# Cross attention: the value projection leaves PSUM through ScalarE without its bias, and the bias goes once through the output matrix

## The chip, the cores and the metric

The kernel runs on one core of a Trainium2 chip. The metric is the device time of one execution in microseconds (us). Three timed runs of the kernel before gave 1253.43, 1254.29 and 1262.91 us; the median is 1254.29 us. One further execution was taken with the hardware profiler on; it took 1261.19 us.

Engine names as the profile has them: PE is TensorE (PEld its weight loads), DVE is VectorE, ACT is ScalarE, POOL is GpSimd, SP is the engine that issues most transfers.

## What is computed

A pre-norm decoder block: self attention with a relative position bias, a cross attention sub-block, and a mixture of experts. The change lies in the first attention of the cross sub-block, which has 8 batches of 256 queries, 1601 context rows of 128 numbers, and 16 heads of 8 numbers. Cut to what matters:

```python
q = _split_heads(x @ qw + qb)
k = _split_heads(ctx @ kw + kb)
v = _split_heads(ctx @ vw + vb)                # vb is cv_b
scores = jnp.einsum('bqhd,bkhd->bhqk', q, k) / np.sqrt(D // H)
probs = jax.nn.softmax(scores + mask, axis=-1)
out = jnp.einsum('bhqk,bkhd->bqhd', probs, v)
...
h = out @ w + b                                # w, b are co_w, co_b
h = h + residual
```

The weights of one softmax row add up to one, so `cv_b` can be left out of `v` and added behind it as `cv_b @ co_w + co_b`.

## The kernel before

All of the cross attention is in `phase_cross`. Its loop, `cross_steps`, has one **step** for each batch and pair of heads: 8 batches of 8 pairs, 64 steps. A step is named here by its pair, p = 0 to 7. The order of work in a step is a list that `cross_plan(p)` writes, and every engine walks the same list and takes from it what is its own; nothing is scheduled at run time. In each step:

- TensorE makes 16 score pieces for the row maxima (`grain`, L1385), which VectorE reduces one by one out of four PSUM banks of their own (`maxima`, L1606). VectorE then joins and negates them (L1613), GpSimd splits them in three bf16 parts, TensorE turns them (`max_rows`, "m", L1434), and ScalarE places them beside the queries (`place_maxima`, L1533).
- TensorE makes the scores again with the keys on the partitions (`scores`, "s", L1403), 13 tiles of up to 128 keys by 512 columns; ScalarE takes the exponential of each (`exponentials`, L1525). In the trace the outputs of L1525 are called PT or XT, by where the buffer lies.
- TensorE multiplies the exponentials with the values VP (`values`, L1423) in three bursts, behind j = 3, 7 and 12 of the 13 places j of the list, and ScalarE copies the result out (L1542).

VP holds for each key tile and head 8 values and a one, so that the sum of the exponentials comes out of the same product.

Each step also carries a piece of the next batch's preparation, put in at places j = 5 and j = 10 of the list: p = 0 and 1 turn the context (T), p = 2 and 3 make keys (K, L1460, taken by ScalarE in L1554), and **p = 4 and 5 make values (V)**. A V piece is four tiles of 128 context rows times the weights in `make_values` (L1467), one PSUM bank, and is taken by VectorE in `take_values` (L1646): one addition of the bias row `cv_b` for each tile, four for a piece. A batch has four pieces, the last with one tile of 65 rows, so 13 additions. In the trace the bias rows lie in a tile called LATE.

The pieces T, K and V share three PSUM banks (the **ring**) with "s" and "m". They are dealt out in the order of the list: whoever is next on TensorE waits in `take_bank` until the bank's last user but two has been read. At j = 5 the list reads s, V, s, s, m; so m takes V's bank and waits for V's reader. The V at j = 10 is followed by two "s" and then a burst of `values`, ahead of the next use of its bank.

The values of the first batch are made ahead of the loop. At the end of the phase GpSimd adds `co_b` to the residual Y, L1752.

Of the kernel before, what the change touches and what calls it, by code (L numbers as in the profile page):

```python
# [1217 lines left out]
def cross_plan(p):  # L1218
# [8 lines left out]
    for j in range(T):  # L1227
# [4 lines left out]
        if j in (5, 10) and rounds:  # L1232
            plan.append(rounds[j // 10])
        if j == 1 and p < 3:
            plan.append((("e", "r", "c")[p], 0, 0))
# [21 lines left out]
def cross_steps(actions):  # L1257

    for step in range(-2, B * PAIRS + 1):
        b, p = divmod(step, PAIRS)  # L1260
        for what, i, ahead in cross_plan(p):
# [8 lines left out]
            elif what == "e":  # L1270
                if b == B:
                    actions[what](b - 1, i)
            elif 0 <= step + ahead < B * PAIRS:
                actions[what](step + ahead, i)


def cross_ring():

    turns = [(what, 0, i) for what in "TKV" for i in range(4)]
    cross_steps({what: lambda unit, i, what=what: turns.append((what, unit, i)) for what in "smceTKV"})  # L1280
# [3 lines left out]
def phase_cross(k):  # L1284
# [22 lines left out]
    with ExitStack() as st:  # L1307
# [14 lines left out]
        KPARTS = k.sb("KPARTS", [128, 3, N], BF16, stack=st)  # L1322
        KF0 = OT[:, 0:4, :].rearrange("p (c j) n -> p c (j n)", c=2)
# [3 lines left out]
        def sem(n):  # L1327
            return k.sem(n, st)
# [10 lines left out]
        v_made, v_taken = sem("v_made"), sem("v_taken")  # L1339
        k_first, q_made, q_taken, q_stored = sem("k_first"), sem("q_made"), sem("q_taken"), sem("q_stored")  # L1340
# [9 lines left out]
        def _(pe):  # L1350

            def take_bank(what, unit, i):

                n = turn[what, unit, i]
                if n >= 3:
# [5 lines left out]
                    elif old in "ce":  # L1361
                        pe.wait_ge(sums_done, a + 1)
                    elif old == "T":
# [107 lines left out]
            prepare = {"T": turn_context, "K": make_keys, "V": make_values}  # L1471
# [39 lines left out]
            for i in range(4):  # L1511
                make_values(0, i)
            cross_steps({"s": scores, "h": last_tile, "g": grain, "v": values, "m": max_rows, "c": batch_values,
                         "e": last_values, "T": turn_context, "K": make_keys, "V": make_values})

        @block.scalar
        def _(act):
# [48 lines left out]

            def take_normed(g):
# [20 lines left out]
            for g in range(2, 4):  # L1588
                take_normed(g)
                take_queries(g)  # L1590
            act.wait_ge(q_stored, 32 * 4)
            act.wait_ge(k_first, 6)
            act.wait_ge(k_rest, 6)
            cross_steps({"s": exponentials, "m": place_maxima, "o": read_sums, "T": take_turned, "K": take_keys})

        @block.vector
        def _(v):
# [41 lines left out]
            def take_values(b, i):  # L1639
                bank = bank_of("V", b, i)  # L1640
                v.wait_ge(v_made, 4 * b + i + 1)
                if i == 0 and b >= 2:
                    v.wait_ge(pv_done, NV * PAIRS * (b - 1))
                for j, t in enumerate(fours[i]):
                    m = rows[t]
                    last = nc.vector.tensor_tensor(VP[b % 2][0:m, t, :, 0:HD],  # L1646
                                                   bank[0:m, 128 * j:128 * (j + 1)].rearrange("p (h d) -> p h d", h=H),
# [935 lines left out]
```

## Time and profile before

| | |
|---|---|
| median of three runs | 1254.29 us |
| the profiled execution | 1261.19 us |
| its span, first to last instruction | 1259.3 us |
| mean granted TensorE clock in it | 0.929 of full speed |
| the loop of 64 steps | about 244 to 869 us of the span |
| a step that prepares nothing (p = 6 or 7) | 8.78 us |
| a step with two V pieces: p = 4, p = 5 | 10.72 us, 10.08 us |

The length of a step is read from the starts of two consecutive ScalarE copies of L1542, of which there is one in each step. TensorE's time in the loop is read from the order of its instructions and from the waits that stand beside them in brackets: idle time ahead of an instruction, and what ended it. "x8" in a line of the timeline is eight merged instructions. TensorE's weight loads run ahead of its products, so an idle time in PEld is no idle time of PE.

### The profile page before, as it was taken

The numbers are of one execution on the slowest core, as the hardware profiler recorded it, in microseconds if no ns is written. First come the engines' busy times: TensorE is split into PE (matmuls) and PEld (weight loads), VectorE is DVE, ScalarE is ACT, GpSimd is POOL, SyncE is SP. The second block draws the span as 40 slices with busy tenths as digits, with TensorE's granted clock in tenths as the row PEclk, the third lists the DMA queues.
The fourth block names the chain that finished last, engine by engine and source line by source line (L and its number), as shares of the span: only waits on it lengthen the run. The fifth ranks groups of instructions, "written<-read, shape, count | busy, mean of one in ns | idle before, by whom it ended". The sixth has DMA issues, their size and how long they took to land. (4 is left out here: it accounts for less than half of the span.)

```text
span 1259.3 us, 32719 instructions
## 1 busy us (share of the span) xinstructions
PE 1061.4 (84%) x11548; PEld 571.8 (45%) x11548; DVE 987.4 (78%) x2786; ACT 858.6 (68%) x1759; POOL 407.2 (32%) x838
## 2 busy tenths in 40 slices
PE   5899984799999999999999999996678879349993
PEld 2444433244444444444444444443334436338882
DVE  7577855688889888898888988993779967766664
ACT  3488862187888878888788887885379955325553
POOL 4222113223050230512305133002533425636661
PEclk8799997699999999999999999999879989669997
DMA  7932215613324133231332303100462031201113
GB/s 192 206 76 60 48 42 131 164 48 90 81 52 114 34 92 79 60 106 34 96 75 67 99 8 98 48 2 8 116 137 69 14 113 50 84 13 45 48 47 115
DMA packets 90178, 96.35 MB, mean 77 GB/s; under 512 B 18569, under 2 KB 76337, under 8 KB 90018
## 3 DMA queue, kind: packets, MB, share of 16 engines
q1 hardware_dynamic: 85922, 87.96, 28.0%
q0 software_dynamic: 2496, 5.12, 1.5%
q8 instruction: 95, 1.56, 0.5%
q10 hardware_dynamic: 1600, 1.18, 0.3%
q14 instruction: 65, 0.53, 0.2%
HBM read 67.62 MB, written 27.82 MB: 76 GB/s over the span
## 5 line engine op out<-in xcount | busy, mean ns | idle before, releaser
L1606 DVE TENSOR_REDUCE MG<-bank 128x1 f32<-128x401 f32 (+1 forms) x1024 | 515.4, 566 | 71.1 <-PE bank L1385 69.5
L1525 ACT ACTIVATE PT<-bank 128x512 f32<-128x512 f32 (+1 forms) x624 | 334.4, 598 | 52.5 <-PE bank L1403 52.0
L1403 PE MATMUL bank<-QP,KP 54*128 54x256 bf16 (+1 forms) x1664 | 253.0, 273 | 10.8 <-ACT PT L1525 1.4
L1385 PE MATMUL bank<-KP,QP 54*128 54x401 bf16 (+1 forms) x1024 | 236.2, 343 | 11.5 <-DMA KP<-ctx_k_parts 6.6
L1423 PE MATMUL bank<-PT,VP 128*9 128x256 f32 (+1 forms) x2688 | 197.2, 366 | 0.8 <-ACT XT L1525 0.8
L1696 POOL TENSOR_TENSOR MP<-MN,ZERO 128x4 bf16<-128x4 f32 x128 | 26.6, 208 | 417.8 <-DVE MN L1613 412.8
L1403 PEld LDWEIGHTS bank<-QP,KP 54*128 54x128 bf16 (+1 forms) x1664 | 111.6, 96 | 100.8 <-ACT PT L1525 24.3
L1385 PEld LDWEIGHTS bank<-KP,QP 54*128 54x128 bf16 x1024 | 75.5, 94 | 121.6 <-DVE MG L1606 97.9
L1525 ACT ACTIVATE XT<-bank 128x512 f32<-128x512 f32 (+1 forms) x208 | 117.1, 599 | 19.6 <-PE bank L1403 19.3
L1030 PE MATMUL bank<-QP,KP 51*128 51x256 bf16 x512 | 96.4, 281 | 22.1 <-ACT QP L959 8.8
L1423 PEld LDWEIGHTS bank<-PT,VP 128*9 128x9 f32 (+1 forms) x2688 | 76.1, 90 | 57.8 <-issue 20.8
L997 PE MATMUL bank<-KP,QP 51*128 51x256 bf16 x512 | 96.5, 285 | 5.4 <-DVE MG L1136 1.6
L1136 DVE CUSTOM_DVE_ANT_0 JUNK<-bank,UQ 128x256 bf16<-128x256 f32 x256 | 92.1, 420 | 0.0
L1423 PE MATMUL bank<-XT,VP 128*9 128x256 f32 (+1 forms) x896 | 90.6, 365 | 0.0
L1142 DVE TENSOR_REDUCE MN<-bank 128x2 f32<-128x512 f32 x128 | 80.9, 682 | 3.2 <-POOL MP L1204 1.2
L1096 ACT ACTIVATE XT<-bank 128x512 f32<-128x512 f32 x128 | 74.3, 602 | 10.1 <-PE bank L1030 9.4
L1187 POOL TENSOR_TENSOR MP<-MN,ZERO 128x8 bf16<-128x8 f32 x128 | 26.6, 208 | 160.9 <-DVE MN L1149 100.0
L959 ACT COPY QP<-bank 3x512 bf16<-3x512 bf16 x96 | 55.2, 575 | 30.2 <-PE bank L1066 29.8
L1030 PEld LDWEIGHTS bank<-QP,KP 51*128 51x128 bf16 x512 | 33.1, 95 | 92.1 <-issue 49.0
L2268 PE MATMUL bank<-WUP,XP 128*128 x234 | 64.1, 409 | 2.7 <-DVE XP L2437 2.7
L1696 POOL TENSOR_TENSOR KPARTS<-XT,ZERO 128x401 bf16<-128x401 f32 (+1 forms) x56 | 47.7, 852 | 40.1 <-ACT XT L1554 37.9
L1533 ACT COPY QP<-bank 3x256 bf16<-3x256 bf16 x128 | 45.3, 354 | 20.9 <-PE bank L1434 20.2
(287 smaller groups left out, 1850.8 us busy)
## 6 DMA issues: line engine op xcount, KB each, us to landing
KP<-ctx_k_parts SPq DMA_DIRECT2D x128, 100.1 KB
ctx_k_parts<-KPARTS SPq DMA_DIRECT2D x16, 600.4 KB
KP<-ctx_k_parts SPq DMA_DIRECT2D x128, 50.0 KB
CN<-in_ctx SPq DMA_DIRECT2D x8, 768.0 KB
RAW<-in_w_gate_up SPq DMA_DIRECT2D x8, 512.0 KB, 3.7
QP<-q_parts SPq DMA_DIRECT2D x20, 192.0 KB
ctx_k_parts<-KPARTS SPq DMA_DIRECT2D x16, 200.1 KB
UQ<-bias_table SPq DMA_DIRECT2D x4, 768.0 KB, 6.4
```

The costliest lines, as they stand in the source:

```text
L997: last = nc.tensor.matmul(bank[:, S * qt:S * (qt + 1)], k.QP[rows, p, a:a + 128], k.KP[rows, p, b * S:(b + 1) * S], start=True, stop=True)
L1030: last = nc.tensor.matmul(bank[:, S * t:S * (t + 1)], k.KP[half(s), p, a:a + 128], k.QP[half(s), p, b * S:(b + 1) * S], start=not bias, st ...
L1096: nc.scalar.activation(PT[n % 8], SCORE[n % 3][:, :], ACT.Exp).then_inc(exp_done, 1)
L1136: last = nc.vector.tensor_tensor_reduce(out=JUNK[:, 2 * (n % 2) + q, :], in0=bank[:, S * q:S * (q + 1)], in1=k.UQ[:, 2 * p + s, 128 * q:12 ...
L1142: nc.vector.tensor_reduce(MN[:, u % 3, j, s, :], bank[:, :].rearrange("p (q n) -> p q n", q=QT), AX.X, ALU.max, negate=True).then_inc(grai ...
L1385: nc.tensor.matmul(GRAIN[n % NG][:, 0:w], k.QP[half, p, b * S + 128 * qt:b * S + 128 * (qt + 1)], k.KP[half, p, a:a + w], start=True, stop ...
L1403: return nc.tensor.matmul(bank[0:rows[t], S * at:S * (at + 1)], k.KP[half, p, 128 * t:128 * t + rows[t]], k.QP[half, p, b * S:(b + 1) * S] ...
L1423: last = nc.tensor.matmul(k.PO[32 * c:32 * c + HD + 1, q:q + w], VP[b % 2][0:rows[t], t, 2 * p + s, :], PT[(T * g + n) % NP][0:rows[t], S ...
L1525: nc.scalar.activation(PT[n % NP][0:rows[t], :], bank_of("s", g, t)[0:rows[t], :], ACT.Exp).then_inc(exp_done, 1)
L1606: nc.vector.tensor_reduce(MG[:, g % 4, 2 * s + qt, chunk:chunk + 1], GRAIN[n % NG][:, 0:w], AX.X, ALU.max).then_inc(m_read, 1)
L1696: return nc.gpsimd.tensor_tensor(out, x, ZERO[:, :].broadcast_to(list(x.shape)), ALU.add)
L2268: last = nc.tensor.matmul(bank[j % 2], XP[:, j % 2, a, :], WUP[:, bass.ds(e, 1), b, n0:n0 + FF].rearrange("p a n -> p (a n)"), start=(n == ...
```

## The change

- ScalarE takes the V pieces instead of VectorE. One copy moves a whole piece, four tiles, without the bias. `take_values` sits on ScalarE's list at the same places, behind the exponentials that stand ahead of it.
- Ahead of the loop, ScalarE copies the first batch's four pieces behind its work on the queries.
- Once, in the first batch, the bias takes its own way: at j = 3 of p = 4 TensorE turns the row `cv_b` ("R"), ScalarE copies it to a new tile BV, at j = 3 of p = 5 TensorE multiplies it with `co_w` ("W"), and VectorE adds the result to the row `co_b` in place. R and W take a bank of the ring each, by the same rule.
- GpSimd's addition of `co_b` at the end waits for that row.

```diff
@@ cross_plan
         if j in (5, 10) and rounds:
             plan.append(rounds[j // 10])
+        if j == 3 and p in (4, 5):
+            plan.append(("RW"[p - 4], 0, 0))
@@ cross_steps
+            elif what in "RW":
+                if b == 0:
+                    actions[what](0, i)
@@ tensor: take_bank, new actions
+                    elif old == "R":
+                        pe.wait_ge(row_read, 1)
+                    elif old == "W":
+                        pe.wait_ge(row_added, 1)
...
+            def turn_row(b, i):
+                pe.wait_ge(late_in, 48)
+                nc.tensor.transpose(take_bank("R", b, i)[:, 0:128], k.ROWS[:, ROW["cv_b"], :],
+                                    k.ID[:, :]).then_inc(row_turned, 1)
+
+            def project_row(b, i):
+                pe.wait_ge(row_read, 1)
+                nc.tensor.matmul(take_bank("W", b, i)[:, 0:128], BV[:, :], k.WVO[:, WQ["C"] + 1, :],
+                                 start=True, stop=True).then_inc(row_made, 1)
@@ scalar
+            def take_values(b, i):
+                bank = bank_of("V", b, i)
+                act.wait_ge(v_made, 4 * b + i + 1)
+                if i == 0 and b >= 2:
+                    act.wait_ge(pv_done, NV * PAIRS * (b - 1))
+                m, n = rows[fours[i][-1]], len(fours[i])
+                nc.scalar.copy(VP[b % 2][0:m, 4 * i:4 * i + n, :, 0:HD],
+                               bank[0:m, 0:128 * n].rearrange("p (t h d) -> p t h d", t=n, h=H)).then_inc(v_taken, 1)
+
+            def read_row(b, i):
+                act.wait_ge(row_turned, 1)
+                nc.scalar.copy(BV[:, :], bank_of("R", b, i)[:, 0:128]).then_inc(row_read, 1)
...
+            act.wait_ge(vp_set, 2)
+            for i in range(4):
+                take_values(0, i)
             act.wait_ge(q_stored, 32 * 4)
@@ vector
-            def take_values(b, i):
-                bank = bank_of("V", b, i)
-                v.wait_ge(v_made, 4 * b + i + 1)
-                if i == 0 and b >= 2:
-                    v.wait_ge(pv_done, NV * PAIRS * (b - 1))
-                for j, t in enumerate(fours[i]):
-                    m = rows[t]
-                    last = nc.vector.tensor_tensor(VP[b % 2][0:m, t, :, 0:HD],
-                                                   bank[0:m, 128 * j:128 * (j + 1)].rearrange("p (h d) -> p h d", h=H),
-                                                   k.ROWS[0:m, ROW["cv_b"], :].rearrange("p (h d) -> p h d", h=H),
-                                                   ALU.add)
-                last.then_inc(v_taken, 1)
+            def add_row(b, i):
+                v.wait_ge(row_made, 1)
+                row = k.ROWS[:, ROW["co_b"], :]
+                nc.vector.tensor_tensor(row, bank_of("W", b, i)[:, 0:128], row, ALU.add).then_inc(row_added, 1)
...
-            v.wait_ge(vp_set, 2)
             v.wait_ge(late_in, 48)
-            for i in range(4):
-                take_values(0, i)
@@ gpsimd
-            pl.wait_ge(late_in, 48)
+            pl.wait_ge(row_added, 1)
```

Three places show what that does to the order on each engine. Line numbers of the changed kernel are higher: L1525 became L1546, L1533 became L1554, L1542 became L1563, L1606 became L1644, L1613 became L1651, L1403 became L1414, L1385 became L1396, and L1423 became L1434.

ScalarE in the step p = 4 of the first batch, from one copy of OT to the next, before:

```order
L1542 COPY OT<-bank 128x256
L1525 ACTIVATE XT<-bank 128x512
L1525 ACTIVATE PT<-bank 128x512 x6
L1525 ACTIVATE XT<-bank 128x512
L1533 COPY QP<-bank 3x256 x2
L1525 ACTIVATE XT<-bank 128x512
L1525 ACTIVATE PT<-bank 65x512
L1525 ACTIVATE PT<-bank 128x512 x3
L1542 COPY OT<-bank 128x256
```

and after, where L1594 is the copy of a V piece into VP and L1599 the copy of the turned row into BV:

```order
L1546 ACTIVATE XT<-bank 128x512
L1546 ACTIVATE PT<-bank 128x512 x3
L1599 COPY BV<-bank 128x128
L1546 ACTIVATE PT<-bank 128x512 x2
L1594 COPY VP_116<-bank 128x64x8
L1546 ACTIVATE PT<-bank 128x512
L1546 ACTIVATE XT<-bank 128x512
L1554 COPY QP<-bank 3x256 x2
L1546 ACTIVATE XT<-bank 128x512
L1546 ACTIVATE PT<-bank 65x512
L1546 ACTIVATE PT<-bank 128x512
L1594 COPY VP_116<-bank 128x64x8
```

The two V copies stand among the exponentials, the first with two exponentials between it and the placing of the maxima (QP); the copy of the row is there in this one step.

VectorE in the steps p = 4 and p = 5 of the first batch, before:

```order
L1606 TENSOR_REDUCE MG<-bank 128x1 x7
L1646 TENSOR_TENSOR VP_116<-bank,LATE 128x16x8 x4
L1606 TENSOR_REDUCE MG<-bank 128x1 x6
L1646 TENSOR_TENSOR VP_116<-bank,LATE 128x16x8 x4
L1606 TENSOR_REDUCE MG<-bank 128x1 x3
L1613 TENSOR_REDUCE MN<-MG 128x4
L1606 TENSOR_REDUCE MG<-bank 128x1 x7
L1646 TENSOR_TENSOR VP_116<-bank,LATE 128x16x8 x4
L1606 TENSOR_REDUCE MG<-bank 128x1 x6
L1646 TENSOR_TENSOR VP_116<-bank,LATE 65x16x8
L1606 TENSOR_REDUCE MG<-bank 128x1 x3
L1613 TENSOR_REDUCE MN<-MG 128x4
```

and after, where L1680 adds the product of the bias to the row `co_b`:

```order
L1644 TENSOR_REDUCE MG<-bank 128x1 x16
L1651 TENSOR_REDUCE MN<-MG 128x4
L1644 TENSOR_REDUCE MG<-bank 128x1 x4
L1680 TENSOR_TENSOR LATE<-bank,LATE 128x128
L1644 TENSOR_REDUCE MG<-bank 128x1 x12
L1651 TENSOR_REDUCE MN<-MG 128x4
```

All 13 additions of a batch are gone from between the reductions; one addition is new, in this batch alone.

TensorE in the step p = 5 of the first batch, around the first burst of `values`, before:

```order
L1403 MATMUL bank<-QP,KP 128x256 x2
L1385 MATMUL bank<-KP,QP 128x401
L1403 MATMUL bank<-QP,KP 128x256 x2
L1423 MATMUL bank<-PT,VP_115 9x256 x8
L1385 MATMUL bank<-KP,QP 128x401 x2
```

and after, where L1489 is the bias times the output matrix:

```order
L1414 MATMUL bank<-QP,KP 128x256 x2
L1396 MATMUL bank<-KP,QP 128x401
L1414 MATMUL bank<-QP,KP 128x256 x2
L1489 MATMUL bank<-WVO,BV 128x128
L1434 MATMUL bank<-PT,VP_115 9x256 x8
L1396 MATMUL bank<-KP,QP 128x401 x2
```

One product is put in ahead of the burst; the turn of the row stands at the same place one step earlier, and nothing else of TensorE's order moves.

## Rows read from the trace of the kernel before

**Rows 1.** The page, busy time and share of the span of each engine.

```profile
PE 1061.4 (84%) x11548; PEld 571.8 (45%) x11548; DVE 987.4 (78%) x2786; ACT 858.6 (68%) x1759; POOL 407.2 (32%) x838
```

**Rows 2.** The page, costliest groups: busy, mean ns of one | idle before.

```profile
L1606 DVE TENSOR_REDUCE MG<-bank 128x1 f32<-128x401 f32 (+1 forms) x1024 | 515.4, 566 | 71.1 <-PE bank L1385 69.5
...
L1646 DVE TENSOR_TENSOR VP<-bank,LATE 128x128 f32<-128x128 f32 (+1 forms) x104 | 23.3, 283 | 4.4 <-PE bank L1467 4.1
```

**Rows 3.** Busy time by step, fourth batch: p = 3, 4, 5, 6.

```profile
core 0: us, PE busy (x) PEld busy (x) DVE busy (x) ACT busy (x) POOL busy (x), PEclk, DMA share, GB/s
517.13:527.12 9.99, 9.55 (x110) 4.23 (x106) 8.33 (x17) 8.71 (x20) 7.94 (x13) 1.00 0.01 2
527.12:537.84 10.72, 9.97 (x122) 5.50 (x118) 9.76 (x25) 7.77 (x18) 2.65 (x7) 1.00 0.67 151
537.84:547.92 10.08, 9.33 (x116) 4.96 (x113) 9.20 (x23) 7.77 (x18) 0.82 (x4) 1.00 0.36 98
547.92:556.70 8.78, 8.23 (x106) 3.74 (x102) 8.11 (x17) 7.52 (x18) 0.82 (x4) 1.00 0.36 97
```

**Rows 4.** Waits of TensorE, 250 to 870 us: total us, times, longest.

```profile
PE bank L1434 <- DVE VP L1646: 7.9, 14, 0.6
PE bank L1434 <- ACT XT L1554: 3.6, 14, 0.3
```

**Rows 5.** Timeline of TensorE in a V step, p = 4: start us, us.

```profile
529.66 1.16 PE L1467 MATMUL bank<-WVO,CT 128*128 128x128 f32 x8
530.75 0.35 PE L1385 MATMUL bank<-KP,QP 54*128 54x398 bf16 x2
...
531.89 0.23 PE L1434 MATMUL bank<-IDB,MP 128*3 128x128 bf16 x2 [0.57 <-DVE VP L1646]
```

**Rows 6.** Timeline of TensorE in a K step, p = 3.

```profile
519.67 0.94 PE L1460 MATMUL bank<-CT,WQK 128*128 128x401 f32 x2
520.55 0.35 PE L1385 MATMUL bank<-KP,QP 54*128 54x398 bf16 x2
...
521.39 0.23 PE L1434 MATMUL bank<-IDB,MP 128*3 128x128 bf16 x2 [0.26 <-ACT XT L1554]
```

**Rows 7.** Timeline of VectorE in the V step.

```profile
530.86 0.88 DVE L1646 TENSOR_TENSOR VP<-bank,LATE 128x128 f32<-128x128 f32 x4
```

**Rows 8.** Timeline of ScalarE in the K step and the V step.

```profile
520.65 0.60 ACT L1554 ACTIVATE XT<-bank,COLS 128x401 f32<-128x401 f32 x1
...
531.35 0.60 ACT L1525 ACTIVATE PT<-bank 128x512 f32<-128x512 f32 x1 [0.67 <-PE bank L1403]
...
535.90 1.08 ACT L1525 ACTIVATE PT<-bank 128x512 f32<-128x512 f32 x2 [0.78 <-PE bank L1403]
```

**Rows 9.** The self attention's value copy on ScalarE, L453: duration ns min/median/max.

```profile
L453 ACT COPY VPS<-bank x4: 587/588/589, 39.3 to 42.6; 128x512 f32<-128x512 f32 x4
```

**Rows 10.** Timeline, first batch: TensorE's turns (p = 0), ScalarE and TensorE (p = 4), last V piece (p = 5).

```profile
265.50 0.66 PE L1452 MATMUL bank<-ID,CN 128*128 128x128 f32 x4
266.09 0.35 PE L1385 MATMUL bank<-KP,QP 54*128 54x398 bf16 x2
...
292.85 1.57 ACT L1525 ACTIVATE PT<-bank 128x512 f32<-128x512 f32 x3
...
293.33 0.62 PE L1423 MATMUL bank<-PT,VP 128*9 128x256 f32 x8
...
310.24 0.43 PE L1467 MATMUL bank<-WVO,CT 128*65 128x128 f32 x2
310.61 0.34 PE L1385 MATMUL bank<-KP,QP 54*128 54x401 bf16 x1
```

**Rows 11.** Timeline ahead of the loop: VectorE, TensorE.

```profile
227.53 2.76 DVE L1646 TENSOR_TENSOR VP<-bank,LATE 128x128 f32<-128x128 f32 x13 [4.07 <-PE bank L1467]
236.56 3.94 DVE L1606 TENSOR_REDUCE MG<-bank 128x1 f32<-128x401 f32 x8 [6.27 <-PE bank L1385]
...
236.03 0.85 PE L1385 MATMUL bank<-KP,QP 54*128 54x401 bf16 x4 [6.64 <-DMA KP<-ctx_k_parts]
```

More of the change, by code:

```diff
@@ L1279, in cross_ring @@
     turns = [(what, 0, i) for what in "TKV" for i in range(4)]
-    cross_steps({what: lambda unit, i, what=what: turns.append((what, unit, i)) for what in "smceTKV"})
+    cross_steps({what: lambda unit, i, what=what: turns.append((what, unit, i)) for what in "smceTKVRW"})
     return turns
@@ L1322, in phase_cross @@
         KPARTS = k.sb("KPARTS", [128, 3, N], BF16, stack=st)
+        BV = k.sb("BV", [128, 128], stack=st)
         KF0 = OT[:, 0:4, :].rearrange("p (c j) n -> p c (j n)", c=2)
@@ L1339, in phase_cross @@
         v_made, v_taken = sem("v_made"), sem("v_taken")
+        row_turned, row_read, row_made, row_added = (sem(n) for n in ("row_turned", "row_read", "row_made", "row_added"))
         k_first, q_made, q_taken, q_stored = sem("k_first"), sem("q_made"), sem("q_taken"), sem("q_stored")
@@ L1469, in make_values @@
                 last.then_inc(v_made, 1)
-            prepare = {"T": turn_context, "K": make_keys, "V": make_values}
+            def turn_row(b, i):
[6 more added lines that the diff above has]
+                                 start=True, stop=True).then_inc(row_made, 1)
             def project_self(g):
@@ L1513, in _ @@
             cross_steps({"s": scores, "h": last_tile, "g": grain, "v": values, "m": max_rows, "c": batch_values,
-                         "e": last_values, "T": turn_context, "K": make_keys, "V": make_values})
+                         "e": last_values, "T": turn_context, "K": make_keys, "V": make_values, "R": turn_row,
+                         "W": project_row})
         @block.scalar
@@ L1593, in _ @@
             act.wait_ge(k_rest, 6)
-            cross_steps({"s": exponentials, "m": place_maxima, "o": read_sums, "T": take_turned, "K": take_keys})
+            cross_steps({"s": exponentials, "m": place_maxima, "o": read_sums, "T": take_turned, "K": take_keys,
+                         "V": take_values, "R": read_row})
         @block.vector
@@ L1683, in _ @@
             normalise(3)
-            v.wait_ge(vp_set, 2)
             v.wait_ge(late_in, 48)
-            for i in range(4):
-                take_values(0, i)
-            cross_steps({"g": maxima, "neg": negate, "r": reciprocals, "c": scale, "e": divide_last, "V": take_values})
+            cross_steps({"g": maxima, "neg": negate, "r": reciprocals, "c": scale, "e": divide_last, "W": add_row})
         @block.gpsimd
```

## The prediction, on record before the changed kernel ran

> **What bounds the kernel now.** I read the shares first: TensorE is busy for 84% of the span and VectorE for 78% [rows 1], which says that they share the work and not where one waits for the other. VectorE's largest group is the row maxima, 515 us; the additions that this change removes are 104 instructions and 23.3 us [rows 2]. That is the most that could be had if VectorE alone set the pace where they stand, and they stand in the steps p = 4 and p = 5 of seven batches, and once ahead of the loop.
>
> The busy times by step come next [rows 3]. A step that prepares nothing takes 8.78 us, with TensorE busy for 8.23 and VectorE for 8.11: neither has much left. The two V steps take 10.72 and 10.08 us. In them VectorE is busy for 9.76 and 9.20 us, some 90%, and a reader may take VectorE for their bound. The K step beside them warns against that: there VectorE does no more than in a plain step, 8.33 us, and still the step takes 9.99 us. What it adds over 8.78 is TensorE's work on the keys. ScalarE is the least busy of the three in a V step, 7.77 us.
>
> So the waits of TensorE decide [rows 4]. In the whole loop it waits for VP 14 times and 7.9 us in all, 0.56 us a time: once in each V step (7 batches, two steps), at "m" behind the first V piece. The 14 second pieces cost it no wait. At the same place behind the first K piece, which ScalarE takes, it waits 14 times and 3.6 us, 0.26 us a time.
>
> **The wait at "m".** In the V step TensorE makes the piece from 529.66 to 530.82; VectorE starts at 530.86, needs 0.88 us for its four additions and ends at 531.74; "m" begins 0.15 us later, at 531.89 [rows 5, 7]. In the K step the piece ends at 520.61, ScalarE starts at 520.65, likewise 0.04 us later, needs 0.60, and "m" follows 0.14 us behind it [rows 6, 8]. The copy that ScalarE is to make is in the trace: the self attention copies four tiles with ScalarE out of PSUM into the same form, 8 values at every ninth place, in 0.588 us, four times within 2 ns [rows 9]. So "m" would begin at 530.86 + 0.59 + 0.14 = 531.59 instead of 531.89. By the durations alone the gain is 0.88 - 0.59 = 0.29 us, by the two waits 0.56 - 0.26 = 0.30 us. I take 0.29, and 14 x 0.29 = **4.1 us less**.
>
> This needs a free ScalarE. It is idle for 0.67 us ahead of the exponential at 531.35 [rows 8], so from 530.68; the copy lies at 530.86 to 531.45, and since two exponentials of 0.60 us take 1.08 us together, the next one may start 0.1 us before that, at 531.35, where it stands now. The cover is thus just enough. Without it each copy would push the exponentials by up to 0.59 us.
>
> **The second piece of a V step.** Nobody waits for its reader now, and two score tiles and a burst lie ahead of the next use of its bank. ScalarE is idle for 0.78 us ahead of the exponential at 535.90 [rows 8]. By the same sum the copy takes 0.59 - 0.1 = 0.5 us of 0.78. I put it at nothing.
>
> **VectorE's free time.** The loop loses 7 x (3 x 0.88 + 0.28) = 20.4 us of VectorE's work. Does it hold up TensorE anywhere but at "m"? I explain the V step by the K step. From the start of a piece to the next product TensorE takes 1.09 us for V and 0.88 for K [rows 5, 6], 0.21 more for each of two pieces, and "m" waits 0.30 more: 0.72 us. The steps differ by 10.72 - 9.99 = 0.73 us [rows 3]. Nothing is left that VectorE's additions would have to answer for. In p = 5 the second piece is the single tile, 0.37 us instead of 0.88 [rows 10]: 9.99 + 0.21 + 0.30 - 0.51 = 9.99 against 10.08 measured. These 0.09 us, 0.6 us in seven batches, may go or stay; I leave them out and keep them for the range. What is late next, once "m" comes earlier, is ScalarE's read of V itself, still some 0.27 us of wait.
>
> **The bias row.** Two products are new on TensorE, in the first batch alone, both ahead of the first burst. The turn costs what one of four turns of the context costs, 0.59 / 4 = 0.15 us, and the product what a single V tile costs, 0.37 us [rows 10]. Each takes a bank of the ring, that of the "s" three places back. There, that is read by the first of the three exponentials from 292.85 on, so until 293.45, while TensorE is at the burst at 293.33 [rows 10]: 0.12 us of wait and some more for the signal, 0.15 us. Together 0.3 us for R and 0.5 for W, **0.8 us more**. The bounds: nothing, if VectorE's and ScalarE's lag at this place hides both; 1.9 us, if each waits a full exponential of 0.60 and costs 0.37. I take 0.8 since it is next to the rows of the place itself. ScalarE's copy of the row is shorter than its V copy, and VectorE's addition is one of 0.28 us [rows 2]; a V piece is the first to need their banks, a burst and two score tiles later.
>
> **Edits at nothing.** Ahead of the loop, VectorE ends its 13 additions at 230.29 and then waits until 236.56, because TensorE waits until 236.03 for the transfer of the keys [rows 11]. ScalarE's four copies, some 2 us from the same point, lie under these 5.7 us; without that cover they would still be no longer than the 2.76 us that they replace. GpSimd's wait is for a row that is ready some 560 us before it is asked for. No transfer is moved or added.
>
> **A rule that speaks against it.** The four additions take 0.88 us and the copy 0.59 us [rows 7, 9], both on fp32 numbers out of PSUM. The Trainium skill, "ScalarE: Activation LUTs", section "Rules for kernel authors", says to use VectorE and not ScalarE for plain arithmetic, because VectorE is up to about three times faster per element in bf16. The trace does not agree here: the four tiles are one instruction on ScalarE and four on VectorE. By that rule the 4.1 us would not be had, and the sum would be the 0.8 us alone.
>
> **The sum.** -4.1 + 0.8 = -3.3 us. The profiled execution took 1261.19 us, 1259.3 of it span and 1.9 around it; changed, it would take 1257.9. It is 6.9 us above the median of the runs, and the steps of the loop that the sum is made of are the same work in both, so I take the difference over: 1254.29 - 3.3 = **1251.0 us**, 0.26% less. About 1%, 12.5 us, is what a measurement of this kernel can tell from no change; the forecast is inside it.
>
> **Rivals.**
>
> *No gain at "m".* ScalarE reaches the copy late, or "m" finds another wait in its place, so that the 0.56 us stay: 1254.29 + 0.8 = 1255.1 us. For it: the cover of 0.67 us is used up to the last 0.1 us. Against it: the K step has the same order of pieces on ScalarE, and its "m" waits 0.26 us.
>
> *VectorE's relief goes further.* The additions stand between the reductions that empty TensorE's four banks, and a free VectorE could let TensorE run ahead. If all 7.9 us of waits and the 0.6 us of p = 5 went, the time would be 1254.29 - 8.5 + 0.8 = 1246.6 us; if all 20.4 us did, 1234.7 us. For it: VectorE at 90% in these steps. Against it: the K step accounts for the V step to 0.01 us in p = 4.
>
> *ScalarE becomes the bound.* If every copy in the loop pushes the exponentials behind it by its own length, and TensorE waits for them at the next bank of the ring, the price is 7 x (3 x 0.59 + 0.28) = 14.4 us, the single tile put at VectorE's 0.28 us, and nothing is gained at "m": 1254.29 + 14.4 + 0.8 = 1269.5 us, slower by 1.2%. It decides where ScalarE's idle time ahead of the next exponential is shorter than 0.5 us. It is 0.67 and 0.78 us, and ScalarE would be busy for about 8.9 of 10.4 us, against 8.71 of 9.99 in the K step; that speaks against it.
>
> That the change does not do what it says is no rival here: the order of the changed kernel has the copies and none of the additions.
>
> **How the numbers follow.** The forecast has 0.70, with its own range from 1249.5 to 1252.5 (the 0.6 us of p = 5, the bounds of the bias row). No gain at "m" has 0.12, VectorE's relief at 1246.6 has 0.10 and in full at 1234.7 has 0.04, ScalarE as the bound has 0.04. Predicted: 1251.0 us. The range from 1246 to 1258 leaves out the two outer cases, 0.08, and takes in the no-gain case with the upper bound of the bias row, 1256.2, and some for the runs, which lie 9 us apart. Faster by over 1%: 0.04; within 1%: 0.92; slower by over 1%: 0.04.
>
> **What would show it.** In the profile after, "m" should wait 14 times for a ScalarE copy of V, 0.25 to 0.30 us each, and never for VectorE; p = 4 should take about 10.43 us and p = 5 about 9.79; K and plain steps should stay at 9.99 and 8.78; the first batch's p = 4 and p = 5 should be longer than the later ones by 0.3 and 0.5 us; the copy should take 0.59 us. The prediction is wrong if the copy takes longer, if the exponentials behind the copies start later against their scores, if p = 4 falls below 10.3 us, or if the time ahead of the loop changes.

## The result, and the profile after

The changed kernel takes 1254.63 us (median of 20 runs, 1248.48 to 1263.5), beside 1260.24 us for the kernel before (20 runs, 1253.43 to 1268.53, the three that the forecast started from among them). The ratio is 0.9953, with a 95% interval from 0.9937 to 0.997: 5.9 us less, and by the interval 3.8 to 7.9 us. Measured once more in another session (experiment 10) it was 0.9969, from 0.9949 to 0.9989: 3.9 us less, 1.4 to 6.4. The ratios are taken over all runs; the medians alone differ by 5.6 and by 2.3 us. The forecast was 1251.0 us, or 3.3 us less, inside a range of 1246 to 1258. The profiled execution took 1254.66 us, 1252.8 of it span, at a clock of 0.928; the forecast for it was 1257.9.

The page after, busy time and share of the span of each engine; beside [rows 1], VectorE has 20 us less and ScalarE 12 us more:

```profile
PE 1064.5 (85%) x11551; PEld 574.7 (46%) x11551; DVE 967.4 (77%) x2683; ACT 870.8 (70%) x1792; POOL 405.4 (32%) x838
```

What VectorE has been rid of has become waiting for TensorE: ahead of its reductions it now stands idle for 93.0 us, before for 71.1 [rows 2].

```profile
L1644 DVE TENSOR_REDUCE MG<-bank 128x1 f32<-128x401 f32 (+1 forms) x1024 | 515.1, 566 | 93.0 <-PE bank L1396 91.6
```

Busy time by step of the kernel after, fourth batch, p = 3, 4, 5, 6; the columns are those of [rows 3]:

```profile
513.38:523.37 9.99, 9.55 (x109) 4.23 (x107) 8.34 (x17) 8.70 (x19) 7.92 (x13) 1.00 0.01 2
523.37:533.78 10.41, 9.96 (x121) 5.54 (x119) 8.34 (x17) 8.74 (x18) 2.99 (x7) 1.00 0.64 142
533.78:543.56 9.78, 9.32 (x115) 4.94 (x113) 8.08 (x16) 8.30 (x18) 0.82 (x4) 1.00 0.45 121
543.56:552.35 8.79, 8.24 (x105) 3.81 (x103) 7.95 (x17) 7.52 (x17) 0.81 (x4) 1.00 0.37 98
```

The V steps lose 0.31 and 0.30 us; the K step and the plain step stand where they stood, within 0.01. In p = 4 VectorE is busy for 1.42 us less than before, TensorE for 0.01 less: the step shrank by idle time of TensorE and by nothing else.

Waits of TensorE from 250 to 870 us in the kernel after (total us, times, longest), beside [rows 4], and the V copy (duration ns min/median/max), beside [rows 9]:

```profile
PE bank L1445 <- ACT VP L1594: 3.7, 14, 0.3
PE bank L1445 <- ACT XT L1575: 3.6, 14, 0.3
```

```profile
L1594 ACT COPY VP<-bank x32: 264/586/588, 223.8 to 774.9; 128x512 f32<-128x512 f32 x24, 65x128 f32<-65x128 f32 x8
```

Timelines of TensorE and of ScalarE in that p = 4 of the kernel after (start us, us), beside [rows 5, 7, 8]:

```profile
526.27 1.16 PE L1478 MATMUL bank<-WVO,CT 128*128 128x128 f32 x8
...
528.20 0.23 PE L1445 MATMUL bank<-IDB,MP 128*3 128x128 bf16 x2 [0.27 <-ACT VP L1594]
```

```profile
526.21 1.08 ACT L1546 ACTIVATE PT<-bank 128x512 f32<-128x512 f32 x2 [0.49 <-PE bank L1414]
527.47 0.58 ACT L1594 COPY VP<-bank 128x512 f32<-128x512 f32 x1 [0.18 <-PE bank L1478]
527.96 0.60 ACT L1546 ACTIVATE PT<-bank 128x512 f32<-128x512 f32 x1
```

The piece ends at 527.43, the copy starts 0.04 us behind it and ends at 528.05, and "m" begins 0.15 us behind that, as it did behind VectorE. The exponential behind the copy starts 0.53 us after the end of the piece (527.96 - 527.43); before, it was 531.35 - 530.82, also 0.53 [rows 5, 8]. The copy has pushed it by nothing.

**Where the two traces differ.** The 12 later V steps are 0.30 us shorter each, 3.6 us. The first batch's two are 0.20 and 0.35 us longer than before, 0.55, since the bias row is made there. So the V steps together gain 3.05 us. The profiled executions are further apart, 1261.19 - 1254.66 = 6.5 us, and the largest difference is not in the loop at all. It is in TensorE's wait for the context of the first batch, whose code is the same in both; before, and then after:

```profile
201.19 1.97 PE L1452 MATMUL bank<-ID,CN 128*128 128x128 f32 x8 [8.82 <-DMA CN<-in_ctx]
```

```profile
195.77 1.97 PE L1463 MATMUL bank<-ID,CN 128*128 128x128 f32 x8 [4.79 <-DMA CN<-in_ctx]
```

These 4.0 us are the larger part of 5.0 us by which the loop starts earlier. In the loop, the after profile gives 2.3 us back in one step: batch 4, p = 1 takes 11.95 us and not 9.66. There VectorE stands still for a transfer, for 1.23 us and not 0.28 as before, and TensorE for VectorE. That accounts for some 0.95 us. TensorE's granted clock then falls from full speed to 0.50, its lower level of 1.2 GHz, from about 496.4 to 499.6 us; over the whole step it is 0.86, where the same step before has 1.00, and the other 1.3 us fall there:

```profile
493.51 0.19 DVE L1656 TENSOR_TENSOR SUMS<-SUMS 128x32 f32<-128x32 f32 x1 [1.23 <-DMA SUMS<-half_sums]
494.58 0.34 PE L1396 MATMUL bank<-KP,QP 54*128 54x398 bf16 x1 [0.94 <-DVE MG L1644]
```

```profile
491.00:502.95 11.95, 10.61 (x112) 4.82 (x107) 8.54 (x19) 8.37 (x19) 0.91 (x5) 0.86 0.14 33
498.00:499.00 1.00, 1.00 (x10) 0.31 (x6) 0.00 (x0) 0.00 (x0) 0.00 (x0) 0.50 0.00 0
```

Whether the change has a part in these two is what experiment 10 asks.

### The profile page after: what moved, and what is told of

Read it like the earlier page. It is cut to its first block and busy times, and to the rows that moved or that the text cites. A ratio compares the mean times of both kernels' runs of the same rounds, so it can differ in the third digit from the quotient of the medians.

```text
span 1252.8 us, 32658 instructions
## 1 busy us (share of the span) xinstructions
PE 1064.5 (85%) x11551; PEld 574.7 (46%) x11551; DVE 967.4 (77%) x2683; ACT 870.8 (70%) x1792; POOL 405.4 (32%) x838
## 5 line engine op out<-in xcount | busy, mean ns | idle before, releaser
L1644 DVE TENSOR_REDUCE MG<-bank 128x1 f32<-128x401 f32 (+1 forms) x1024 | 515.1, 566 | 93.0 <-PE bank L1396 91.6
L1546 ACT ACTIVATE PT<-bank 128x512 f32<-128x512 f32 (+1 forms) x624 | 334.4, 598 | 39.2 <-PE bank L1414 38.8
L1414 PE MATMUL bank<-QP,KP 54*128 54x256 bf16 (+1 forms) x1664 | 253.5, 273 | 10.9 <-ACT PT L1546 1.6
L1396 PE MATMUL bank<-KP,QP 54*128 54x401 bf16 (+1 forms) x1024 | 236.4, 344 | 11.2 <-DMA KP<-ctx_k_parts 5.0
L1434 PE MATMUL bank<-PT,VP 128*9 128x256 f32 (+1 forms) x2688 | 197.9, 367 | 0.8 <-ACT XT L1546 0.8
L1414 PEld LDWEIGHTS bank<-QP,KP 54*128 54x128 bf16 (+1 forms) x1664 | 111.7, 96 | 101.2 <-ACT PT L1546 24.5
L1396 PEld LDWEIGHTS bank<-KP,QP 54*128 54x128 bf16 x1024 | 75.2, 94 | 121.6 <-DVE MG L1644 98.2
L1546 ACT ACTIVATE XT<-bank 128x512 f32<-128x512 f32 (+1 forms) x208 | 117.1, 599 | 17.4 <-PE bank L1414 17.4
L1434 PEld LDWEIGHTS bank<-PT,VP 128*9 128x9 f32 (+1 forms) x2688 | 76.4, 90 | 57.6 <-issue 20.4
L1434 PE MATMUL bank<-XT,VP 128*9 128x256 f32 (+1 forms) x896 | 90.6, 365 | 0.0
L1554 ACT COPY QP<-bank 3x256 bf16<-3x256 bf16 x128 | 45.3, 354 | 17.2 <-PE bank L1445 16.4
```

The lines of the kernel that those rows point to most:

```text
L1396: nc.tensor.matmul(GRAIN[n % NG][:, 0:w], k.QP[half, p, b * S + 128 * qt:b * S + 128 * (qt + 1)], k.KP[half, p, a:a + w], start=True, stop ...
L1414: return nc.tensor.matmul(bank[0:rows[t], S * at:S * (at + 1)], k.KP[half, p, 128 * t:128 * t + rows[t]], k.QP[half, p, b * S:(b + 1) * S] ...
L1434: last = nc.tensor.matmul(k.PO[32 * c:32 * c + HD + 1, q:q + w], VP[b % 2][0:rows[t], t, 2 * p + s, :], PT[(T * g + n) % NP][0:rows[t], S ...
L1546: nc.scalar.activation(PT[n % NP][0:rows[t], :], bank_of("s", g, t)[0:rows[t], :], ACT.Exp).then_inc(exp_done, 1)
L1644: nc.vector.tensor_reduce(MG[:, g % 4, 2 * s + qt, chunk:chunk + 1], GRAIN[n % NG][:, 0:w], AX.X, ALU.max).then_inc(m_read, 1)
```

## The experiments

**My theory:** the time of a V step hangs on how long the reader of the first V piece holds the bank that "m" waits for; which engine reads it, and how much VectorE has to do, do not matter. **The rivals:** VectorE's additions held the step up as a whole; or the gain comes from outside the V steps, from ahead of the loop or from the second pieces. "Gain" and "loss" below are against the kernel before, timed in the same session.

**1 to 3. One part alone.** The kernel before, with ScalarE taking only some pieces. What ScalarE copies lacks its bias in these three kernels, so that part of the values has none; there is no bias row to make.

```diff
+def ON_ACT(b, i):
+    return b > 0 and i in (0, 2)        # experiment 1: the first pieces
+    return b > 0 and i in (1, 3)        # experiment 2: the second pieces
+    return b == 0                       # experiment 3: ahead of the loop
...
+            def take_values(b, i):                                     # scalar: as in the change
+                if not ON_ACT(b, i):
+                    return
...
             def take_values(b, i):                                     # vector
+                if ON_ACT(b, i):
+                    return
```

> The kernel before with ScalarE copying only the first V piece of each V step (j = 5); the second pieces and the first batch's values stay with VectorE, and the bias row has no products of its own. The copied pieces go without their bias, so part of the values lacks it. Wait theory (the gain is the wait at m, nothing else): m waits 14 times 0.27 us for ScalarE, p = 4 falls to 10.42 and p = 5 to 9.78 us as in the changed kernel, in the first batch too; the loop is 14 x 0.30 = 4.2 us shorter, ratio about 0.9967. Relief theory (VectorE's free time is what counts): 12.3 of the 20.4 us of moved work, so some 60% of the gain per V step, p = 4 near 10.54.

> The counterpart: ScalarE copies only the second V piece of each V step (j = 10), without its bias; the first pieces and the first batch stay with VectorE. Wait theory: m still waits 14 times 0.56 us for VectorE, p = 4 stays at 10.72 and p = 5 at 10.08 us, change 0 in the loop, ratio 1.000 within what can be measured. Relief theory: 8.1 of 20.4 us moved, 40% of the gain, p = 4 near 10.60.

> Only the first batch's four pieces, ahead of the loop, are copied by ScalarE (without their bias); the whole loop is that of before. Wait theory: nothing, the copies lie under the wait for the keys; ratio 1.000, p = 4 and p = 5 at 10.72 and 10.08. Rival (part of the measured 5.9 us is a gain ahead of the loop, where the changed kernel's profile was 5.0 us ahead of before at the first step's end): 2 to 5 us less, ratio 0.996 to 0.998, and the first step's end near 257.6 us in the profile instead of 262.6.

Experiment 1 gave 1253.9 us against 1259.23, ratio 0.9965 (0.9943 to 0.9987); experiment 2 1261.41, 1.0005 (0.9988 to 1.0023); experiment 3 1260.72, 1.0012 (0.9992 to 1.0032). Busy time in p = 4 and p = 5 of the fourth batch with the first pieces on ScalarE, then the waits of TensorE:

```profile
520.56:530.98 10.42, 9.97 (x121) 5.56 (x119) 8.70 (x20) 8.27 (x18) 3.01 (x7) 1.00 0.64 141
530.98:540.76 9.78, 9.33 (x115) 4.84 (x113) 8.46 (x19) 8.26 (x18) 0.82 (x4) 1.00 0.40 100
```

```profile
PE bank L1438 <- ACT VP L1579: 3.7, 14, 0.3
```

The same with the second pieces on ScalarE:

```profile
528.16:538.88 10.72, 9.97 (x121) 5.56 (x119) 9.07 (x21) 8.26 (x18) 3.01 (x7) 1.00 0.65 143
538.88:548.96 10.08, 9.33 (x115) 4.95 (x113) 8.81 (x20) 7.82 (x18) 0.82 (x4) 1.00 0.35 90
```

```profile
PE bank L1438 <- DVE VP L1667: 7.9, 14, 0.6
```

In both, one piece's additions have left VectorE in p = 4, which was busy for 9.76 us there [rows 3]. Where the first piece's left (8.70 us), the step has the whole gain of the change; where the second's left (9.07 us), it has none to the hundredth. With the first batch's pieces alone the V steps are 10.72 and 10.08 as well; p = 4:

```profile
524.40:535.12 10.72, 9.96 (x121) 5.56 (x119) 9.43 (x24) 7.77 (x16) 3.02 (x7) 1.00 0.65 144
```

That refutes VectorE's load as the cause, and the second pieces and the time ahead of the loop with it.

**4. No bias row.** The changed kernel without R and W; its result lacks the bias of the values altogether.

```diff
-        if j == 3 and p in (4, 5):
-            plan.append(("RW"[p - 4], 0, 0))
...
-            pl.wait_ge(row_added, 1)
+            pl.wait_ge(late_in, 48)
```

> The changed kernel without the turn and the product of the bias row (the bias is left out). Wait theory: p = 4 and p = 5 of the first batch are 10.42 and 9.78 us like those of the later batches, against 10.91 and 10.43 in the changed kernel: 1.14 us less than the changed kernel, 4.2 less than before, ratio to before about 0.9967, if what the changed kernel's profile gained ahead of the loop is chance; about 0.994 if it is not.

It took 1255.7 us, ratio 0.9971 (0.9951 to 0.9992). The first batch's V steps are 10.42 and 9.78 us like all others; in the changed kernel they are 10.91 and 10.43. So the row costs 0.49 + 0.65 = 1.14 us. The first batch's p = 4 and p = 5 in the changed kernel, then in this one:

```profile
287.06:297.97 10.91, 10.27 (x122) 5.71 (x120) 8.33 (x17) 8.91 (x20) 3.00 (x7) 1.00 0.66 145
297.97:308.40 10.43, 9.79 (x117) 5.24 (x115) 8.27 (x17) 8.31 (x19) 0.81 (x4) 1.00 0.37 103
...
290.19:300.61 10.42, 9.97 (x121) 5.56 (x119) 8.34 (x17) 8.75 (x19) 3.01 (x7) 1.00 0.64 142
300.61:310.39 9.78, 9.33 (x115) 4.94 (x113) 8.07 (x16) 8.31 (x19) 0.82 (x4) 1.00 0.45 119
```

The row's place in the changed kernel, TensorE and then VectorE in the first batch:

```profile
288.58 0.30 PE L1484 MATMUL bank<-ID,LATE 128*128 128x128 f32 x1 [0.19 <-ACT PT L1546]
288.81 0.62 PE L1434 MATMUL bank<-PT,VP 128*9 128x256 f32 x8
...
299.49 0.46 PE L1489 MATMUL bank<-WVO,BV 128*128 128x128 f32 x2 [0.19 <-ACT PT L1546]
299.88 1.05 PE L1434 MATMUL bank<-PT,VP 128*9 128x256 f32 x16
```

```profile
300.30 0.28 DVE L1680 TENSOR_TENSOR LATE<-bank,LATE 128x128 f32<-128x128 f32 x1
```

From start to start R takes 0.23 us and W 0.39, and each waits 0.19 for the exponential that holds its bank: 0.42 and 0.58. The remaining 0.07 us of each is an overlap that is lost. Without R, in this run, the burst starts at 291.45, 0.07 us before the last score product ahead of it ends (290.63 + 0.89 = 291.52); R's wait begins only when that product has ended:

```profile
290.63 0.89 PE L1412 MATMUL bank<-QP,KP 54*128 54x256 bf16 x4
291.45 0.62 PE L1432 MATMUL bank<-PT,VP 128*9 128x256 f32 x8
```

**5. One addition for a piece.** The kernel before in full, with VectorE adding the bias to a whole piece in one instruction.

```diff
-                for j, t in enumerate(fours[i]):
-                    m = rows[t]
-                    last = nc.vector.tensor_tensor(VP[b % 2][0:m, t, :, 0:HD],
-                                                   bank[0:m, 128 * j:128 * (j + 1)].rearrange("p (h d) -> p h d", h=H),
-                                                   k.ROWS[0:m, ROW["cv_b"], :].rearrange("p (h d) -> p h d", h=H),
-                                                   ALU.add)
-                last.then_inc(v_taken, 1)
+                m, n = rows[fours[i][-1]], len(fours[i])
+                row = k.ROWS[0:m, ROW["cv_b"], :].rearrange("p (h d) -> p h d", h=H).unsqueeze(1)
+                nc.vector.tensor_tensor(VP[b % 2][0:m, 4 * i:4 * i + n, :, 0:HD],
+                                        bank[0:m, 0:128 * n].rearrange("p (t h d) -> p t h d", t=n, h=H),
+                                        row.broadcast_to([m, n, H, HD]), ALU.add).then_inc(v_taken, 1)
```

> The kernel before with one VectorE addition for a whole V piece (the bias row broadcast over its four tiles) in place of four; the reference is computed in full. Wait theory: m waits for as long as the piece's reader takes, whichever engine it is. The nearest rows for one VectorE operation of 128x512 fp32 with PSUM on one side are 0.69 us (the experts' multiply), against 0.88 for four: m waits 0.37 us, p = 4 near 10.53, p = 5 near 9.89, 14 x 0.19 = 2.7 us less than before, ratio 0.9979. Engine theory (the gain needs VectorE out of the piece): no gain, 1.000.

It took 1256.66 us against 1259.91, ratio 0.9984 (0.9962 to 1.0005). The time does not separate it from no change, but the trace does. Busy time by step, the wait of TensorE, the addition's duration:

```profile
524.58:535.11 10.53, 9.97 (x121) 5.57 (x119) 9.24 (x18) 7.76 (x16) 3.01 (x7) 1.00 0.64 141
535.11:545.00 9.89, 9.33 (x115) 4.95 (x113) 8.89 (x20) 7.76 (x17) 0.81 (x4) 1.00 0.37 97
```

```profile
PE bank L1434 <- DVE VP L1646: 5.3, 14, 0.4
```

```profile
L1646 DVE TENSOR_TENSOR VP<-bank,LATE x32: 276/692/693, 228.0 to 776.8; 128x512 f32<-128x512 f32 x24, 65x128 f32<-65x128 f32 x8
```

Four additions took 0.88 us, one takes 0.69: 0.19 less, and p = 4 and p = 5 are 0.19 us shorter each. So some two thirds of the change's gain at "m" (0.19 of 0.30) is one instruction in place of four. The rest, 0.69 against 0.59, comes with two things at once, the other engine and a copy in place of an addition, and no run parts them at this size. At 128 x 128 a plain VectorE copy out of PSUM took no less than the addition of [rows 2] in the kernel before, 0.286 us against 0.283, which speaks for the engine:

```profile
L485 DVE COPY WQK<-bank 128x128 f32<-128x128 f32 x2 | 0.5, 286 | 0.4 <-PE bank L359 0.4
```

**6. The row ahead of the loop.** The changed kernel in full, with R and W behind the first batch's V pieces, where TensorE waits for the keys anyway.

```diff
-        if j == 3 and p in (4, 5):
-            plan.append(("RW"[p - 4], 0, 0))
...
-    turns = [(what, 0, i) for what in "TKV" for i in range(4)]
+    turns = [(what, 0, i) for what in "TKV" for i in range(4)] + [("R", 0, 0), ("W", 0, 0)]
...
             for i in range(4):
                 make_values(0, i)
+            turn_row(0, 0)
+            project_row(0, 0)
```

`read_row(0, 0)` and `add_row(0, 0)` stand at the same place on ScalarE and VectorE.

> The changed kernel with the turn and the product of the bias row ahead of the loop, behind the first batch's values, where TensorE waits 5 us for the keys; the reference is computed in full. Wait theory: p = 4 and p = 5 of the first batch fall from 10.91 and 10.43 to 10.42 and 9.78, 1.14 us less than the changed kernel, 4.2 less than before, ratio to before about 0.9967. Rival: the two products and their readers come late enough to delay the first step, then no gain over the changed kernel.

It took 1254.72 us, ratio 0.9958 (0.9938 to 0.9979). TensorE ahead of its loop:

```profile
226.44 0.27 PE L1482 MATMUL bank<-ID,LATE 128*128 128x128 f32 x1
227.38 0.49 PE L1487 MATMUL bank<-WVO,BV 128*128 128x128 f32 x2 [0.67 <-ACT BV L1599]
231.91 0.85 PE L1394 MATMUL bank<-KP,QP 54*128 54x401 bf16 x4 [4.04 <-DMA KP<-ctx_k_parts]
```

The row is done and 4 us of the wait are left. The first batch's V steps are 10.41 and 9.78 us: the 1.14 us are gone. This is the best version by its steps, 4.2 us less than before; the intervals are too wide to tell it from the changed kernel.

**7 and 8. The piece one place later.** If "m" waits because the piece stands two score tiles ahead of it, another place in the list should free it. Experiment 7 moves the first pieces of T, K and V from j = 5 to j = 6 in the kernel of experiment 6, experiment 8 does so in the kernel before.

```diff
-        if j in (5, 10) and rounds:
+        if j in (6, 10) and rounds:
```

> As the run before it, and the first T, K or V piece of a step is put in at j = 6 instead of 5, so that m takes the bank of a score tile instead of the piece's. Wait theory: m's remaining waits (0.27 us behind V, 0.26 behind K, 0.19 behind T, 14 each, 10 us in all) go, as far as the exponential of that score tile is not later: up to 10 us less than the run before it, p = 4 near 10.15 and p = 5 near 9.52, ratio to before down to 0.989. Rival (other waits take their place at once, since TensorE, ScalarE and VectorE are all near full): 0 to 2 us.

> The kernel before with nothing changed but the first T, K or V piece at j = 6 instead of 5; the reference is computed in full. Wait theory: the wait at m behind V (0.56 us, 14 times) and behind K and T goes, whatever engine reads the piece: p = 4 near 10.15, p = 5 near 9.52, up to 14 us less than before, ratio down to 0.989. If instead VectorE's additions bound the V step once m is out of the way, p = 4 stays over 10.4.

Neither gained, both lost: 1262.94 us, ratio 1.0021 (1.0004 to 1.0038), and 1262.71 us, 1.0025 (1.0007 to 1.0044). Busy time in p = 4 of experiment 7, then of experiment 8; then, for experiment 7, the waits of TensorE and the place in its timeline; last, the score products between the piece and "m" in experiment 1:

```profile
529.50:540.15 10.65, 10.17 (x121) 5.71 (x119) 8.34 (x17) 8.76 (x18) 3.11 (x7) 1.00 0.64 142
```

```profile
524.16:534.82 10.66, 10.18 (x121) 5.72 (x119) 9.49 (x24) 7.78 (x17) 3.12 (x7) 1.00 0.63 141
```

```profile
PE bank L1476 <- ACT PT L1546: 4.2, 14, 0.3
PE bank L1469 <- ACT PT L1546: 2.7, 7, 0.4
```

```profile
532.99 1.16 PE L1476 MATMUL bank<-WVO,CT 128*128 128x128 f32 x8 [0.30 <-ACT PT L1546]
534.09 0.34 PE L1394 MATMUL bank<-KP,QP 54*128 54x401 bf16 x1
534.27 0.38 PE L1412 MATMUL bank<-QP,KP 54*128 54x256 bf16 x2
534.57 0.23 PE L1443 MATMUL bank<-IDB,MP 128*3 128x128 bf16 x2
```

```profile
524.56 0.35 PE L1389 MATMUL bank<-KP,QP 54*128 54x398 bf16 x2
524.74 0.39 PE L1407 MATMUL bank<-QP,KP 54*128 54x256 bf16 x4
```

The wait at "m" is gone, but the piece itself, V in L1476 and K in L1469, now waits 0.30 to 0.39 us for the exponential that holds its bank. For V that is 0.03 us more than "m" waits for the copy in experiment 1; the other 0.20 us of the longer step stand as busy time of TensorE (10.17 against 9.97 in experiment 1, with 121 products in both). The timelines show where: between the piece and "m" experiment 1 has two pieces of the maxima and four score products, experiment 7 has one and two, and both take the same time (0.39 us for the four, 0.38 for the two), since in experiment 1 they start in pairs some 0.01 us apart. The half that now stands ahead of the piece saves nothing behind it, and ahead of it costs some 0.21 us, read from the starts of the single products. What the pair does show besides: with "m" out of the way, four additions on VectorE and one copy on ScalarE give the same step, 10.66 and 10.65 us, although VectorE is busy for 9.49 us in the one and 8.34 in the other. That p = 4 stays over 10.4 had been put down beforehand as a sign of VectorE as the bound; with the same step on ScalarE it is none. Against the kernel before, the V steps of experiment 8 are 0.06 us shorter; what makes it slower are the K steps, read from the copies of OT like the others, with 10.88 and 10.21 us for 10.59 and 9.99. The reader costs time only where somebody waits for it.

**9. A longer reader.** The kernel before with VectorE's four additions of the first pieces made twice, the first time into a spare tile that nobody reads.

```diff
+                if b > 0 and i in (0, 2):
+                    for j in range(4):
+                        nc.vector.tensor_tensor(SPARE[:, j, :, :],
+                                                bank[:, 128 * j:128 * (j + 1)].rearrange("p (h d) -> p h d", h=H),
+                                                k.ROWS[:, ROW["cv_b"], :].rearrange("p (h d) -> p h d", h=H), ALU.add)
                 for j, t in enumerate(fours[i]):
```

> The kernel before, and VectorE reads each first V piece of a V step twice: four additions into a spare tile, then the four into VP; the reference is computed in full. Wait theory: the piece's bank is free 0.88 us later, so m waits 1.44 us, p = 4 near 11.60 and p = 5 near 10.96, 14 x 0.88 = 12.3 us more than before, ratio 1.0098: the wait at m is paid one for one by the whole kernel. Rival: part of a longer wait is absorbed by the work that is ready behind it, less than 8 us more.

It took 1272.06 us against 1261.16, ratio 1.0089 (1.0066 to 1.0112). Busy time in p = 4 and p = 5, and the wait of TensorE:

```profile
527.90:539.41 11.51, 9.97 (x121) 5.56 (x119) 10.22 (x28) 7.90 (x17) 3.02 (x7) 1.00 0.64 144
539.41:550.28 10.87, 9.33 (x115) 4.92 (x113) 9.98 (x27) 7.90 (x17) 0.82 (x4) 1.00 0.42 106
```

```profile
PE bank L1435 <- DVE VP L1652: 19.0, 14, 1.4
```

The wait grows by 19.0 - 7.9 = 11.1 us, or 0.79 a time, and the steps by 0.79 each (10.72 to 11.51, 10.08 to 10.87): one for one. Four more additions in a row cost 0.79 and not 0.88, since one takes 0.283 us and the next starts 0.20 behind it ((0.88 - 0.283) / 3, [rows 2, 7]): 4 x 0.20 = 0.80.

**10. The changed kernel again.** No edit; a second profile and a second session.

> The changed kernel as it is, once more. By the steps of the loop it is 12 x 0.30 less the first batch's 0.55 = 3.1 us faster than before, ratio 0.9975; the first comparison gave 0.9953 (0.9937 to 0.997). Wait theory: this one lies between the two, with the loop's V steps at 10.42 and 9.78 again, and TensorE's wait for the context ahead of the loop differs from the 4.79 us of the first profile by a microsecond or more, since it is a matter of the single execution. Rival (the change itself shortens what lies ahead of the loop): 4.8 us again and 0.9953 or lower.

It took 1258.82 us against 1261.16, ratio 0.9969 (0.9949 to 0.9989). Its V steps are those of the first profile (10.41 to 10.42 and 9.78; first batch 10.91 and 10.43), and so is the wait at "m", 3.7 us in 14 times.

The 63 steps between the first and the last copy of OT took 602.96 us, 3.33 less than the 606.29 before; the long p = 1 step is not there (9.67 us, at full clock). The context came late, as before:

```profile
200.08 1.97 PE L1463 MATMUL bank<-ID,CN 128*128 128x128 f32 x8 [8.42 <-DMA CN<-in_ctx]
```

Over the 12 profiles of this study that wait, whose code is the same in all, lies between 4.4 and 8.8 us. The first copy of OT starts between 257.7 and 263.7 us, on the average at 260.6, in the six profiles where VectorE takes the first batch's values, and between 257.6 and 262.8, on the average at 260.4, in the six where ScalarE does. So nothing speaks for the 4 us ahead of the loop being the change's.

The long p = 1 step is less clear. Only one other profile has it, that of experiment 6 (12.32 us), where VectorE's wait for that transfer is 1.65 us and the clock of the step 0.86 again; in the other ten profiles the wait is at most 0.78 us, the step at most 10.28 and the clock 1.00. Both long ones are among the five profiles of the changed kernel and its variants, and the same kernel as it is has once had it and once not. What makes the transfer late is not shown.

## Why the prediction was right, step by step

- **What bounds the V step.** "So the waits of TensorE decide": right. Four lengths of the reader, its engine aside, give four lengths of p = 4: 0.59 us 10.42, 0.69 us 10.53, 0.88 us 10.72, and 0.79 more 11.51. Each is the difference of the reader's lengths to 0.01 or 0.02 us.
- **The wait at "m".** It was put at 4.1 us less; [rows 4] and the wait after give 7.9 - 3.7 = 4.2, the steps 0.30 each. All named lines came: 14 waits of 0.26 us, the copy 0.586 us, p = 4 at 10.42 for 10.43, p = 5 at 9.78 for 9.79.
- **ScalarE's cover.** Right: the exponential behind the copy keeps its 0.53 us. ScalarE is busy for 8.74 us in p = 4; it was put at about 8.9.
- **The second pieces, VectorE's free time, ahead of the loop.** All were put at nothing, and are nothing by experiments 2 and 3. ScalarE's cover for the second piece was read too wide: of its 0.78 us only the last 0.53 lie behind the end of the piece (534.21 + 1.16 = 535.37 to 535.90), as little as for the first. It was enough: in the kernel after the exponential there also starts 0.53 us behind the piece. A time ahead of the loop that changes was named as a sign of being wrong; it did change in the first profile, by 5.0 us, and experiment 10 gives the reason to call that chance. The 0.09 us left over in p = 5 stayed, for p = 5 shrank by the same 0.30 as p = 4; they were no part of VectorE's load either, as experiment 2 shows.
- **The bias row.** The direction was right and the size was off: 0.8 us in the sum, 1.14 measured, inside its bounds of 0 to 1.9. "Together 0.3 us for R and 0.5 for W" was 0.49 and 0.65. R takes 0.23 us and not 0.15 to the next product, both wait 0.19 and not 0.15, and the overlap that each breaks, 0.07, was left out.
- **The rivals.** "No gain at m" and "VectorE's relief goes further" fall with experiments 1 and 2, "ScalarE becomes the bound" with the exponentials, which did not move.
- **The rule of the Trainium skill.** "ScalarE: Activation LUTs", "Rules for kernel authors", prefers VectorE for plain arithmetic. Here the whole piece takes 0.692 us on VectorE, with the bias, and 0.586 on ScalarE, without it, fp32 out of PSUM both; the measurement decides, and for this piece it speaks for ScalarE. Another page of the Trainium skill says why the factor of that rule is not to be had: "VectorE: DVE Perf Modes", section "The perf-mode tier table (the rule you actually need)", gives `tensor_tensor` with an operand in PSUM no mode above the single one. The trace does not name the mode; that the 0.692 us lie above the copy's 0.586 fits.
- **The size.** By steps the change is worth 4.2 - 1.14 = 3.1 us, the forecast was 3.3. The timed 3.9 us (1.4 to 6.4) of the second session holds that; the 5.9 us (3.8 to 7.9) of the first do not quite. In that session's profiles 5.0 of the 6.5 us lay ahead of the loop, 4.0 of them in a wait that comes and goes with unchanged code. Whether that was so in its other runs can't be seen, and what lies between 3.1 and 5.9 us stays open.
- **The level.** 1251.0 us rested on a median of three runs, 1254.29; twenty runs of the same kernel gave 1260.24. From there the same sum would have been 1260.24 - 3.3 = 1256.9. So the level was 5.95 us too low and the timed difference of the medians, 5.6 us, was 2.3 more than forecast; the two partly cancel, and that 1251.0 lies only 3.6 under the measured 1254.63 is to that extent luck. The range of 12 us also held the rival without a gain (1255.1): that the time fell inside it says little, and the mechanism is shown by the steps and the experiments. The forecast's own narrower range, 1249.5 to 1252.5, follows at its upper end from no sum; its terms give 1249.6 and 1252.1.

## What to carry to other kernels

Before work is moved off a busy engine, look for who waits for that work: 14 of 28 pieces in the loop carried the whole gain, and 90% busy VectorE carried none. A PSUM bank that someone waits for is worth one instruction rather than four: on VectorE that alone gave 0.19 us a time (four on ScalarE were not run). Work that is done once belongs where an engine waits for a transfer; in the loop the row cost 1.14 us, ahead of it nothing.

## What the runs showed of the hardware that was not expected

- Moving the piece by one place took away the wait at "m" and made both kernels slower; where ScalarE reads, p = 4 takes 0.23 us more than in experiment 1. Only 0.03 us of that (0.30 - 0.27) is waiting; the other 0.20 us are score products that had started in pairs with others and now take time of their own.
- The wait for the context transfer varies from 4.4 to 8.8 us between executions, and the step p = 1 of the fourth batch from 9.53 to 12.32, 4.4 and 2.8 us of spread beside a change worth 3.1. Two single profiles would have given a wrong account of it.
- A VectorE wait of 1.23 us for a transfer cost its step 2.3 us: TensorE stood idle for 0.94 us behind it, and then its granted clock was 0.50 for some 3 us. In the loop this is seen in the two profiles with the longest such waits (1.23 and 1.65 us) and in none of the other ten.
- A copy of 128 x 512 fp32 numbers out of PSUM took ScalarE 0.586 us and a VectorE addition of the same piece 0.692 us.
